# A GpSimd memset of an unused buffer behind each pair of scatters in the attention loop

## What was changed

A semaphore `s_pause` is added. After the two scatters of each tile, GpSimd waits for its memset of the tile before and then sets 256 columns of `xs[1]` to zero; `xs[1]` is not in use until the expert stage. SyncE waits for all 41 memsets before it loads the first slot.

```diff
+        s_pause = sem("scatter_pauses")
...
+            sp.wait_ge(s_pause, TILES)
             load_slot(0, 0, True)
             load_slot(1, 1, True)
...
                         pool.indirect_dma_start(disp, bass.IndirectOffsetOnAxis(
                             ap=posu[c % XBUF][:, 2 * j + k:2 * j + k + 1], axis=0), xfd[c % XBUF][:, j, :], None
                             ).then_inc(s_scat[c % XBUF][j], 16)
+                    pauses = 4 * c + j
+                    if pauses:
+                        pool.wait_ge(s_pause, pauses)
+                    pool.memset(xs[1][:, 0:2 * P], 0.0).then_inc(s_pause, 1)
```

## What the kernel has to compute

```python
h = concatenate([tok(x), txt], axis=1)               # 32 x 164 x 192
h = h + attn(layernorm(h))                           # attn: x + retrieved @ w_out.T
h = h + ffn(layernorm(h))
# ffn: 8 experts, the best 2 of each token
xf = rms_norm(x) * norm_w
probs = softmax(xf @ router_w.T); top_idx = top_k(probs, 2)
y = sum over the two experts: probs_e * (silu(xf @ gate_e.T) * (xf @ up_e.T)) @ down_e.T
return y + residual
```

## Baseline

| | us |
|---|---|
| median of 3 runs | 612.3 (612.24 to 613.14) |
| the profiled execution's own time | 609.65 |
| its span | 607.9 |
| PE busy | 493.3 |
| DVE busy | 366.1 |
| ACT busy | 283.5 |
| POOL busy | 188.9 |

### Profiler output for the unedited kernel

One profiled execution on the slowest core, in us unless ns is written; L12 is line 12 of the kernel. 1 busy time (PEld: TensorE's weight loads), 2 busy tenths in 40 slices (PEclk: granted clock), 3 DMA queues, 4 the chain that ended last, 5 costly groups with the idle time before them and its releaser, 6 DMA issues.

```text
span 607.9 us, 12710 instructions
## 1 busy us (share of the span) xinstructions
PE 493.3 (81%) x3128; PEld 463.4 (76%) x3129; DVE 366.1 (60%) x1254; ACT 283.5 (47%) x702; POOL 188.9 (31%) x270
## 2 busy tenths in 40 slices
PE   4899769999898887009999999999999999996000
PEld 2699769988677776009999999999999999996000
DVE  2644656333989898904556665556655556664297
ACT  0265475343887777504444444444444444443100
POOL 0000000000377777740333333333333333334000
PEclk9999798976999999557999999999999999999555
DMA  8992020740133434232222222222222222220995
GB/s 347 434 390 105 1 104 1 232 157 16 34 100 105 126 104 126 94 98 55 67 71 76 76 76 73 65 75 76 76 76 71 70 71 76 76 76 33 308 358 136
DMA packets 55579, 71.62 MB, mean 118 GB/s; under 512 B 18961, under 2 KB 50258, under 8 KB 54018
## 3 DMA queue, kind: packets, MB, share of 16 engines
q1 hardware_dynamic: 41408, 48.12, 25.0%
q0 software_dynamic: 8208, 16.95, 7.8%
q10 hardware_dynamic: 5938, 6.26, 3.0%
HBM read 49.43 MB, written 21.86 MB: 117 GB/s over the span
## 4 chain that ended last, share of the span: by engine, by line
PE 59%; DVE 21%; ACT 6%; DMA 5%; issue 4%; POOL 2%; ACTq 1%; SPq 1%; DVEq 0%; POOLq 0%
PE bank L921 5%; PE bank L920 5%; PE bank L917 5%; PE bank L919 5%; PE bank L918 5%; PE bank L928 5%; DVE hres L1310 4%; PE bank L937 4%; PE pair L937 4%; DMA band<-in_bands 4%; PE pair L906 3%; ACT sqjunk L447 3%; PE bank L698 3%; PE pair L822 3%; DVE stats L1146 2%
## 5 line engine op out<-in xcount | busy, mean ns | idle before, releaser
L654 POOL DMA_INDIRECT disp<-xf,posu x82 | 83.6, 1020 | 182.3 <-ACT xf L557 159.1
L666 POOL DMA_INDIRECT ydram<-ysb,dnow x89 | 87.3, 981 | 69.4 <-POOL dnow L663 67.1
L1275 DVE TENSOR_TENSOR hh<-sg,bank 128x384 f32<-128x384 f32 x89 | 49.3, 554 | 95.2 <-ACT sg L614 95.2
L614 ACT ACTIVATE sg<-bank 128x384 f32<-128x384 f32 x89 | 43.7, 491 | 113.3 <-PE bank L921 113.3
L698 PE MATMUL bank<-wcT,imgT 128*128 128x193 f32 x432 | 78.2, 343 | 10.8 <-DVE tmp L1015 8.8
L698 PEld LDWEIGHTS bank<-wcT,imgT 128*128 128x128 f32 x432 | 76.2, 201 | 12.4 <-DVE tmp L1015 8.5
L917 PE MATMUL bank<-wa,xh 128*128 x178 | 68.1, 383 | 0.0
L921 PE MATMUL bank<-wa,xl 128*128 x178 | 60.7, 341 | 0.0
L920 PE MATMUL bank<-wa,xh 128*128 x178 | 60.6, 340 | 0.0
L919 PE MATMUL bank<-wa,xl 128*128 x178 | 60.5, 340 | 0.0
L918 PE MATMUL bank<-wa,xh 128*128 x178 | 60.1, 338 | 0.0
(11 more groups left out here) (228 smaller groups left out, 1088.0 us busy)
## 6 DMA issues: line engine op xcount, KB each, us to landing
xs<-disp SPq DMA_DIRECT2D x89, 96.0 KB, 1.9
imgT<-in_pixels SPq DMA_DIRECT2D x4, 1536.0 KB, 17.9
band<-in_bands SPq DMA_DIRECT2D x4, 1536.0 KB, 13.1
yall<-ydram SPq DMA_DIRECT2D x5, 768.0 KB, 13.6
yall<-ydram ACTq DMA_DIRECT2D x5, 768.0 KB, 14.7
hres<-in_text SPq DMA_DIRECT2D x1, 3072.0 KB, 34.0
wa<-in_gate_up_w SPq DMA_DIRECT2D x8, 384.0 KB, 8.7
ring<-in_gate_up_w SPq DMA_DIRECT2D x32, 96.0 KB
```

What stands on the lines that cost most here:

```text
L654: pool.indirect_dma_start(disp, bass.IndirectOffsetOnAxis(ap=posu[c % XBUF][:, 2 * j + k:2 * j + k + 1], axis=0), xfd[c % XBUF][:, j, :], None
L666: pool.indirect_dma_start(ydram, bass.IndirectOffsetOnAxis(ap=dnow[b][:], axis=0), ysb[b][:], None).then_inc(s_ys[b], 16)
```

## A guess before measuring

GpSimd's row of 82 back-to-back scatters was taken to bound the part ahead of the expert stage; 41 memsets at 0.43 us add 17.6 us to 612.3 us, predicting 630.0 us, range 623.0 to 642.0.

## Timing with the edit

Change in run time: +0.59%.

With the memsets the kernel takes 613.82 us (median of 34 executions) against 610.28 us for the kernel before (34 executions beside them): a ratio of 1.0059, 95% interval 1.0035 to 1.0083. That is 3.6 us slower, between 2.1 and 5.1 us. The predicted 630.0 us (range 623 to 642) meant 17.7 us more than before; the direction was right, the size was nearly five times too large. The 630.0 us stood on 612.3 us, the median of three executions; over all 34 the kernel before takes 610.28.

The account below looks back on a forecast made before the run.

Parts of the forecast that it names:

- What bounds the stage: From 159.8 us on, GpSimd's 82 back-to-back scatters bound; whatever lengthens their row moves the expert stage by as much.
- The length of the memset: On GpSimd between scatters: by the slope of two measured memsets, 256 columns take about 0.30 us.
- The gap: GpSimd's 0.30 us idle after each scatter, called the unknown; with it a tile was taken to pay 0.43 us.
- low case: GpSimd's scatter row: the 0.30 us gap belongs to starting a scatter alone; a tile pays 0.30 to 0.35 us.
- high case: GpSimd's scatter row: a gap stands on both sides of the memset; a tile pays 0.6 us.
- the way to end not slower: Memset runs inside GpSimd's 0.30 us gap after each scatter; time stays 612.3 us; chance within 0.2% 0.04, faster 0.02.
- VectorE's part: In the attention loop, VectorE, busy over 80% of it, may stretch the memset somewhat; no separate size given.
- The terms put at nothing: Slot table, buffer reuse and TensorE's clock, beside or after the scatter row: each was to add no further time.
- VectorE's table of the slots' rows: Beside the scatters: ready at 258.4 us, 9 us before the last scatter, and stays hidden.
- Reuse of the three buffers: Attention loop: slower scatters hold up VectorE and ScalarE, costing nothing further, as GpSimd still has two chunks queued.
- A longer idle: TensorE before the expert stage: its clock is at half speed before the restart already, so longer idle loses no more.

## Looking back

### Why the prediction was right in direction and wrong in size

The main cause of the measured outcome: GpSimd's row of scatters sets when the expert stage starts, and a memset of 128x256 f32 put behind each pair of scatters lengthens that row by only 0.19 to 0.20 us per tile. Of the 41 memsets 40 lie in the row: 7.6 to 8.0 us in all, of which about 2.5 us come back because scatters are held up beside VectorE for less time (nearly as many of them, but each shorter). In the traces the row grew from 108.3 to 113.4 us, by 5.1 us; the time grew by 3.6 us (2.1 to 5.1).

**What bounds the stage.** The prediction said that the 82 scatters stand back to back and that whatever lengthens them moves everything behind. That held. With two memsets behind each pair the row was 17.3 us longer and the kernel 17.4 us slower (ratio 1.0286); with a memset behind each single scatter 12.5 us and 14.9 us (1.0245). Four executions of the kernel and one trace of the row stand behind each of these pairs, so the difference between 12.5 and 14.9 us is not resolved.

**The length of the memset.** Predicted about 0.30 us; the trace shows 0.33. Nearly right.

**The gap, which is the step that failed.** The prediction took 0.43 us per tile, 17.6 us in all, a value between a low case of 0.30 to 0.35 us (the 0.30 us gap belongs to the scatter and stays whole) and a high case of 0.6 us. Both cases treated the gap as something that a memset leaves whole or doubles. It does neither: the memset starts in the instant the scatter ends, and 0.17 us of gap are left of 0.30, behind the memset. The price is 0.33 + 0.17 - 0.30 = 0.20 us, and start to start a tile grew from 2.53 to 2.72 us; 40 times that is 7.6 to 8.0 us. With the memset cut to one column, 0.12 us long, the price vanished: a tile recurred after 2.52 us and the kernel took 610.48 against 609.70 us (ratio 1.0013, interval 0.9979 to 1.0047). So the way to end not slower that the prediction gave a small chance, a memset running inside the gap, is real in part: 0.13 of the 0.33 us fit, and the whole of a memset of one column. What GpSimd does in the gap no trace here shows. The forecast growth of 17.7 us was 14.1 us too high, and this step is some 10 us of it.

**VectorE's part had the wrong sign.** The prediction let VectorE stretch the memset. No memset was stretched (325 to 337 ns each), not even the five that started well inside a VectorE operation with two SBUF inputs. It is the scatters that such operations hold up: what they take above 0.97 us each is 4.8 us in all before and 2.3 us after (0.15 us of either is the very first scatter, which no such operation holds). The memsets shift when the scatters start, and fill some of the time in which they would be held. With VectorE's weight subtractions cut to two columns, and no memsets, the row lost 4.1 us and the kernel 4.5 us (ratio 0.9926), and on that base the memsets cost 7.5 us of row in place of 5.1. How much is given back differs from kernel to kernel, and presumably depends on how the two engines fall into step: 2.5 us with one memset per pair, 3.1 us with one per scatter, 0.6 us with two per pair, and -0.4 us with the one-column memset (one trace each). So this is a second cause, shown to exist; what sets its size is not shown.

**What is left.** The row grew by 5.1 us and the median by 3.6. The interval just reaches 5.1. From TensorE's restart to the end the profiled execution after was 1.3 us shorter than the one before (333.6 against 334.9 us); the traces of the five other kernels, with nothing changed there either, have 333.9 to 335.0 us, so most of that is spread between executions. How far the length of the row itself varies from one execution of a kernel to the next is open, with one trace of each.

**The terms put at nothing held.** VectorE's table of the slots' rows, which was to stay hidden behind the scatters, was ready at 262.5 us, while the last scatter started at 274.4. Reuse of the three buffers of `xf` and `posu`, which was to cost nothing, left no gap over 0.50 us between two scatters (memset and 0.17 us), so GpSimd never ran out of input. A longer idle was to cost TensorE no clock: its granted clock was 0.50 from 250 to 280 us, as it had been before from 250 us until the restart.

### What to carry to other kernels

Price an instruction put into a back-to-back row by how much later the next one starts, not by its reported length plus the gaps seen elsewhere; when the gap's nature is unknown, let the range reach down to the length less the whole gap. When GpSimd issues indirect DMAs on the critical path, list the VectorE operations with two SBUF inputs that run beside them: here cutting 28 of them to two columns took 4.1 us off the row and 4.5 us off the kernel, about what 41 memsets had added (at the price of wrong results; moving them instead was not tried).

### What the runs showed of the hardware

- An indirect scatter of 128 rows of 195 floats costs GpSimd 0.96 us and a gap of 0.30 us, 1.26 us in all, and the gap falls to 0.17 us behind a memset of 256 columns and to 0.19 us behind one of 1 column.
- A scatter that starts well inside a VectorE operation with two SBUF inputs ends 0.82 to 0.85 us after that operation does, in the kernel before up to 0.76 us late. Over the traces of the seven kernels (before, after and five variants) every scatter that starts 0.10 us or more after the operation and over 0.17 us ahead of its end is held, and none is that starts up to 0.09 us after it (187.59 us, behind L1211 at 187.53, took 0.96 us). Beside a VectorE operation with one input in PSUM and one in SBUF (128x512, 0.66 us) none of 29 was held.
- Reported lengths on GpSimd do not add up: two memsets of 0.33 and 0.32 us start 0.25 us apart, and the pair adds 2.97 - 2.53 = 0.44 us to a tile. The Trainium skill, page "Perfetto Trace Analysis", section "GPSIMD Engine Instruction", advises timing GpSimd by the start-to-start spacing of consecutive instructions rather than by the reported span. The traces agree: by spacing the second memset takes 0.25 us, and 0.32 us by its report.
